# Local attention of a decoder layer: the second 128 queries as two 64-query blocks

### Which function is being tuned?

```python
q, k, v = split(x @ w_qkv.T)          # 4 batches, 256 tokens, 16 heads of 128
q, k = rope(q, k)
valid = (j > i - 64) & (j <= i)       # each query sees itself and 63 keys before it
att = softmax(where(valid, q @ k.T / sqrt(128), -inf))
x = layernorm(x + (att @ v) @ w_o.T)
x = layernorm(x + cross_attention(x, ctx_1024))
x = layernorm(x + dense_and_lora_experts(x))
```

### Which lines change?

The second 128 queries are cut into 64 and 64. Each block has the 128 keys that it can see: queries 128 to 191 have keys 64 to 191 (laid in the order 128 to 191, 64 to 127), queries 192 to 255 have keys 128 to 255. A row of scores is 128 + 128 wide. The two blocks are scored by matmuls with a stationary tile of 64 columns, into partitions 0 to 63 and 64 to 127 of the bank. The transposes are two instead of three, and the zeroed gap in `probs` is gone. The attention product takes three stationary tiles of values instead of two, with 128, 64 and 64 moving columns; the third tile (the halves of the first two, swapped) is made by two more ScalarE copies.

```diff
--- before.py
+++ after.py
@@ -42,8 +42,7 @@
 LAST_IT = HALVES * PASS - 1
 PAIR = 2 * SEQ
 S0 = SEQ // 2
-S1 = SEQ - WINDOW
-SW = S0 + S1
+SW = 2 * S0
 FW = DM + EXPERTS + EXPERTS * RANK
 PIECE = 512
 QK_H0, QK_H1, WV, WO = range(4)
@@ -80,9 +79,9 @@
         qr = sb("qr", [P, 2, PAIR])
         kr = sb("kr", [P, 2, PAIR])
         masked = sb("masked", [P, 2, SW])
-        probs = sb("probs", [P, 2, S0 + SEQ])
+        probs = sb("probs", [P, 2, SW])
         probs_T = sb("probs_T", [P, 2, SW])
-        vals = sb("vals", [P, 2, 2, 2, 2 * HD])
+        vals = sb("vals", [P, 2, 2, 3, 2 * HD])
         head_hi = sb("head_hi", [P, SLOTS, PAIR], F32R)
         head_lo = sb("head_lo", [P, SLOTS, PAIR], F32R)
         energy = sb("energy", [P, BATCH, 2, SEQ])
@@ -386,8 +385,14 @@
                     wait(pe, masked_done, it, slot, 2, b - 1)
                     o = b * SEQ
                     pe.matmul(bank_s[b][:, 0:S0], q[:, o:o + P], k[:, o:o + P], start=True, stop=True)
-                    pe.matmul(bank_s[b][:, S0:SW], q[:, o + P:o + SEQ], k[:, o + WINDOW:o + SEQ],
-                              start=True, stop=True).then_inc(scores_ready, 1)
+                for b in range(2):
+                    o = b * SEQ
+                    third, fourth = o + P, o + P + WINDOW
+                    near = k[:, o + WINDOW:o + P + WINDOW].rearrange("p (a n) -> p a n", a=2)[:, ::-1, :]
+                    pe.matmul(bank_s[b][0:WINDOW, S0:SW], q[:, third:fourth], near,
+                              start=True, stop=True, skip_group_check=True)
+                    pe.matmul(bank_s[b][WINDOW:P, S0:SW], q[:, fourth:o + SEQ], k[:, third:o + SEQ],
+                              start=True, stop=True, skip_group_check=True).then_inc(scores_ready, 1)
 
             def transposes(it, slot):
                 for b in range(2):
@@ -395,8 +400,7 @@
                     wait(pe, t_copied, it, slot, 2, b - 1)
                     t, p = bank_t[b], probs[:, b, :]
                     pe.transpose(t[:, 0:P], p[:, 0:P], ident[:, :])
-                    pe.transpose(t[:, P:2 * P], p[:, P:2 * P], ident[:, :])
-                    pe.transpose(t[:, P + WINDOW:SW], p[:, 2 * P:3 * P], ident[:, :]).then_inc(t_ready, 1)
+                    pe.transpose(t[:, P:SW], p[:, P:SW], ident[:, :]).then_inc(t_ready, 1)
 
             def attend(it, slot):
 
@@ -407,10 +411,13 @@
                     wait(pe, t_copied, it, slot, 2, b + 1)
                     o = b * SEQ
                     v = vals[:, pair, b, :, j * HD:(j + 1) * HD]
-                    pe.matmul(bank_o[:, o:o + P + WINDOW], v[:, 0, :], probs_T[:, b, 0:P + WINDOW],
-                              start=True, stop=False, skip_group_check=True)
-                    pe.matmul(bank_o[:, o + P:o + SEQ], v[:, 1, :], probs_T[:, b, P + WINDOW:SW],
-                              start=False, stop=True, skip_group_check=True).then_inc(o_ready, 1)
+                    third, fourth = P, P + WINDOW
+                    pe.matmul(bank_o[:, o:o + third], v[:, 0, :], probs_T[:, b, 0:third],
+                              start=True, stop=True, skip_group_check=True)
+                    pe.matmul(bank_o[:, o + third:o + fourth], v[:, 2, :], probs_T[:, b, third:fourth],
+                              start=True, stop=True, skip_group_check=True)
+                    pe.matmul(bank_o[:, o + fourth:o + SEQ], v[:, 1, :], probs_T[:, b, fourth:SW],
+                              start=True, stop=True, skip_group_check=True).then_inc(o_ready, 1)
 
             def add_residual(part, bank, stop):
                 return pe.matmul(bank[:, 0:DM], ident[:, :], acc[:, part[0], :], start=False, stop=stop)
@@ -686,7 +693,7 @@
                     dve.reciprocal(rinv[:, b, :], rsum[:, b, :]).then_inc(rinv_done, 1)
                     wait(dve, rinv_done, it, slot, 2, b + 1)
                     dve.tensor_scalar(probs[:, b, 0:S0], probs[:, b, 0:S0], rinv[:, b, 0:1], None, ALU.mult)
-                    dve.tensor_scalar(probs[:, b, P + WINDOW:], probs[:, b, P + WINDOW:], rinv[:, b, 1:2],
+                    dve.tensor_scalar(probs[:, b, S0:SW], probs[:, b, S0:SW], rinv[:, b, 1:2],
                                       None, ALU.mult).then_inc(probs_done, 1)
 
             def head_low(it, slot):
@@ -857,8 +864,6 @@
                 dve.wait_ge(x3_summed, end(part))
                 norm_sums(2, part)
 
-            for b in range(2):
-                dve.memset(probs[:, b, P:P + WINDOW], 0.0).then_inc(zeroed, 1)
             dve.memset(power[:, :], -0.5).then_inc(zeroed, 1)
             split_x_first()
             dve.wait_ge(x_split, 1)
@@ -928,15 +933,17 @@
                     wait(act, t_ready, it, slot, 2, b - 1)
                     act.activation(probs[:, b, 0:S0], masked[:, b, 0:S0], ACT.Exp, bias=nmin[:, b, 0:1],
                                    scale=-1.0, accum_out=rsum[:, b, 0:1])
-                    act.activation(probs[:, b, P + WINDOW:], masked[:, b, S0:SW], ACT.Exp, bias=nmin[:, b, 1:2],
+                    act.activation(probs[:, b, S0:SW], masked[:, b, S0:SW], ACT.Exp, bias=nmin[:, b, 1:2],
                                    scale=-1.0, accum_out=rsum[:, b, 1:2]).then_inc(exp_done, 1)
 
             def copy_values(it, slot):
                 pair, b = divmod(slot, 2)
                 wait(act, v_ready, it, slot, 1, 1)
                 wait(act, o_ready, it, 2 * pair, 2, -4)
-                act.activation(vals[:, pair, b, :, :].rearrange("p m n -> p (m n)"), bank_vy[:, :],
-                               ACT.Copy).then_inc(v_copied, 1)
+                low, high = slice(0, WINDOW), slice(WINDOW, P)
+                act.activation(vals[:, pair, b, 0:2, :].rearrange("p m n -> p (m n)"), bank_vy[:, :], ACT.Copy)
+                act.activation(vals[low, pair, b, 2, :], bank_vy[low, 2 * HD:4 * HD], ACT.Copy)
+                act.activation(vals[high, pair, b, 2, :], bank_vy[high, 0:2 * HD], ACT.Copy).then_inc(v_copied, 1)
 
             def step(it, slot):
                 if present(it, slot, -1):
@@ -1042,7 +1049,7 @@
             weight_high(QK_H0, 0, 0)
             for n in (1, 2, 3):
                 add_bias(n)
-            act.wait_ge(zeroed, 3)
+            act.wait_ge(zeroed, 1)
             all_steps(act, step)
 
             copy_probs(LAST_IT, 2)
@@ -1140,7 +1147,7 @@
                 pool.tensor_tensor(rows(part), rows(part), ff(part)[:, :, 0:DM],
                                    ALU.add).then_inc(base_done, part[1])
 
-            pool.wait_ge(zeroed, 3)
+            pool.wait_ge(zeroed, 1)
             weight_low(QK_H0, 0, 0)
             all_steps(pool, step)
 
@@ -1194,10 +1201,11 @@
     inv_freq = (f32(1.0) / f32(10000.0) ** (np.arange(0, HD, 2, dtype=f32) / f32(HD))).astype(f32)
     angle = inv_freq[:, None] * np.arange(SEQ, dtype=f32)[None, :]
     cos, sin = np.cos(angle).astype(f32), np.sin(angle).astype(f32)
-    query = np.arange(P)[:, None]
-    key0, key1 = np.arange(S0)[None, :], np.arange(WINDOW, SEQ)[None, :]
-    seen = np.concatenate([(key0 <= query) & (key0 > query - WINDOW),
-                           (key1 <= query + P) & (key1 > query + P - WINDOW)], axis=1)
+    row, col = np.arange(P)[:, None], np.arange(S0)[None, :]
+    query = P + row
+    key = np.where((row < WINDOW) & (col >= WINDOW), col, P + col)
+    seen = np.concatenate([(col <= row) & (col > row - WINDOW),
+                           (key <= query) & (key > query - WINDOW)], axis=1)
     expert = np.arange(EXPERTS)
     lay |= {
         "rope_cos": np.tile(np.concatenate([cos, cos]), (1, 2)),
```

### Where does the old version spend its time?

One profiled execution on the slowest core, in us unless ns is written; L12 is line 12 of the kernel. 1 busy time (PEld: TensorE's weight loads), 2 busy tenths in 40 slices (PEclk: granted clock), 3 DMA queues, 4 the chain that ended last, 5 costly groups with the idle time before them and its releaser, 6 DMA issues.

```text
span 339.2 us, 7039 instructions
## 1 busy us (share of the span) xinstructions
PE 320.8 (95%) x2048; PEld 287.2 (85%) x2048; DVE 292.0 (86%) x923; ACT 161.1 (47%) x496; POOL 164.5 (49%) x157
## 2 busy tenths in 40 slices
PE   5799799999999999999999999999999999999894
PEld 2579698999999999999999999999998878987772
DVE  0699999899989998999999989998999999978784
ACT  2486554555555555544444444444444335442351
POOL 0647756566656665654444444444446333413433
PEclk9999989999999999999999999999999999999999
DMA  6905202122211121011010110001101000000002
GB/s 209 407 23 154 81 13 64 62 65 63 62 62 62 62 62 62 31 34 31 31 34 31 33 34 32 31 31 31 31 31 33 0 3 0 1 33 3 0 14 79
DMA packets 9926, 17.98 MB, mean 53 GB/s; under 512 B 1200, under 2 KB 2224, under 8 KB 9776
## 3 DMA queue, kind: packets, MB, share of 16 engines
q1 hardware_dynamic: 9904, 17.71, 15.9%
HBM read 16.66 MB, written 1.05 MB: 52 GB/s over the span
## 4 chain that ended last, share of the span: by engine, by line
DVE 57%; issue 20%; ACT 10%; PE 6%; POOL 2%; DMA 2%; DVEq 1%; ACTq 1%; SPq 1%; POOLq 0%
DVE rope L671 12%; DVE rope L669 11%; DVE rope L670 7%; DVE head_lo L694 6%; ACT probs L929 5%; ACT probs L931 5%; DVE masked L679 3%; DMA stage<-w_qk_dram 2%; DVE stats L769 2%; DVE probs L689 2%; DVE acc L701 2%; DVE rinv L686 2%; DVE acc L779 2%; POOL rstd L1127 1%; DVE probs L688 1%
## 5 line engine op out<-in xcount | busy, mean ns | idle before, releaser
L1085 POOL TENSOR_TENSOR qk_lo<-stage,qk_hi 128x512 fp32r<-128x512 f32 x32 | 41.9, 1311 | 68.5 <-ACT qk_hi L911 68.5
L1092 POOL TENSOR_TENSOR qr<-rope 128x512 f32<-128x512 f32 x32 | 40.7, 1272 | 46.1 <-DVE rope L671 46.1
L929 ACT ACTIVATE probs<-masked,nmin 128x128 f32<-128x128 f32 x64 | 25.3, 395 | 69.2 <-DVE nmin L679 69.2
L1092 POOL TENSOR_TENSOR kr<-rope 128x512 f32<-128x512 f32 x32 | 41.3, 1292 | 25.5 <-DVE rope L671 25.5
L938 ACT ACTIVATE vals<-bank_vy 128x512 f32<-128x512 f32 x32 | 19.1, 596 | 55.0 <-PE bank_vy L344 54.7
L344 PE MATMUL bank_vy<-v_hi,x_hi 128*128 (+1 forms) x128 | 36.8, 288 | 0.8 <-DVE acc L701 0.7
L344 PE MATMUL bank_vy<-o_hi,head_hi 128*128 (+1 forms) x122 | 36.9, 302 | 0.0
L344 PE MATMUL bank_vy<-v_hi,x_lo 128*128 (+1 forms) x128 | 36.2, 282 | 0.0
L344 PE MATMUL bank_vy<-v_lo,x_hi 128*128 (+1 forms) x128 | 36.1, 282 | 0.0
L679 DVE CUSTOM_DVE_ANT_0 masked<-bank_s,mask 128x128 f32<-128x128 f32 (+1 forms) x128 | 34.1, 319 | 2.2 <-issue 1.0
L344 PE MATMUL bank_vy<-o_hi,head_lo 128*128 (+1 forms) x122 | 34.4, 282 | 0.0
(11 more groups left out here) (175 smaller groups left out, 967.2 us busy)
## 6 DMA issues: line engine op xcount, KB each, us to landing
stage<-w_qk_dram SPq DMA_DIRECT2D x32, 256.0 KB, 2.7
stage<-w_v_dram SPq DMA_DIRECT2D x8, 256.0 KB, 3.0
stage<-w_o_dram SPq DMA_DIRECT2D x8, 256.0 KB, 2.8
acc<-x_nat_dram SPq DMA_DIRECT2D x1, 1024.0 KB, 7.7
kr<-ctx_T_dram SPq DMA_DIRECT2D x2, 256.0 KB, 3.3
rope<-x_T_dram SPq DMA_DIRECT2D x1, 512.0 KB, 6.3
energy<-x_T_dram SPq DMA_DIRECT2D x1, 512.0 KB, 5.0
out_dram<-acc SPq DMA_DIRECT2D x2, 256.0 KB, 2.5
```

Source lines behind the costliest of these rows:

```text
L929: act.activation(probs[:, b, 0:S0], masked[:, b, 0:S0], ACT.Exp, bias=nmin[:, b, 0:1], scale=-1.0, accum_out=rsum[:, b, 0:1])
L1085: pool.tensor_tensor(weight_part(piece, it, slot, 1), staged(piece), weight_part(piece, it, slot, 0).bitcast(F32), ALU.subtract).then_inc( ...
L1092: pool.tensor_tensor(dst[:, slot % 2, :], rope[:, n, :], rope[:, n + 1, :], ALU.add).then_inc(rotated, 1)
```

### What were the times without the change?

| | |
|---|---|
| time, median of 3 runs | 341.1 us (340.87 to 341.48) |
| profiled execution, its own time / span | 341.19 us / 339.2 us |
| busy over the span | PE 95%, DVE 86%, ACT 47%, POOL 49% |
| busy in 120 to 150 us | PE 30.00 us, DVE 26.74 us, ACT 15.95 us |
| one step: starts of the `head_lo` subtraction (L694) | 150.81, 159.29, 167.77 us: 8.48 us |
| DVE waits for ACT's exponentials (L686), 150 to 250 us | 5.6 us in 11 waits |
| ACT copies values (L938, 128x512) | 0.60 us each, done as soon as PE has them |
| first value matmul of a step / end of the VectorE addition it waits for (L701) | 202.23 us / 201.87 us |

### What did the forecast say?

PE and VectorE were taken to bound the kernel together; PE's step growing 0.15 to 0.23 us over some 26 steps adds 4 to 6 us, less 1 us where VectorE alone sets the end: 345.0 us, range 336.5 to 348.5.

### Faster or slower?

Slower: a run takes 3.6% more time than it did.

The changed kernel takes 353.5 us (352.8 to 353.7, 4 runs) against 341.0 us; the ratio is 1.0359, with a 95% interval of 1.0330 to 1.0388. The prediction was 345.0 us with 336.5 to 348.5: the side was right, the size was not. The profiled execution took 352.8 us, its span is 350.8 us (339.2 before).

What follows compares the result with a forecast made beforehand.

Steps and rivals of the forecast that it cites:

- That PE and VectorE bound the kernel together: Middle of the kernel: PE issues without a gap, VectorE waits only 0.5 us; the slower after the change sets the step.
- VectorE's own gain: VectorE's masking, normalising and exponential get narrower: some 0.19 us a step, 6 us in 32 steps with PE out of the way.
- The transposes: On PE, two transposes fewer a step save 0.22 us.
- The scores: On PE, six matmuls of 128 columns instead of four: 1.10 to 1.32 us, less if the two 64-column halves overlap.
- The attention product: On PE, each pass needs a 128-column stationary tile: a batch costs 0.66 instead of 0.54 us, 0.23 us more a step.
- the sign it was read from: A load of attention's stationary tile lasts 50 ns longer than a transpose's, taken to mean about 0.11 us a pass.
- ScalarE's two copies: Two extra copies, estimated 0.3 us each, before the copy of transposed probabilities; they eat most of any score-overlap gain.
- Its lower figure for PE's step: Low end of PE's forecast growth of 0.15 to 0.23 us a step, over some 26 PE-bound steps.
- The strongest way to the other side: Value loads hide behind 64-column passes, attention falls 0.2 us, VectorE's 8.3 us sets the step: 336.5 us; faster had 0.32.

### Why was the prediction right in direction and too low in size?

The main cause of the slowdown is TensorE's step, which grew from 8.51 to 9.11 us, in two parts that add up: attention waits for ScalarE behind the two new copies of values, and the attention matmuls of 64 columns cost as much as those of 128. With the copies left out the changed kernel took 342.7 us instead of 353.5 us, with the copies kept and attention in 8 passes of 128 columns a step instead of 12 it took 342.9 us, and with both 335.0 us. So each part is worth about 11 us alone, and together they are worth 18.6 us: once both are gone, VectorE sets the step at 8.3 us and the rest of PE's gain isn't seen.

**That PE and VectorE bound the kernel together**, so that the slower of the two after the change sets the step, held. PE had no gap, and VectorE only its wait for the exponentials. VectorE's own gain, forecast at 0.19 us a step and 6 us in all, came out too: with the two copies and the extra attention passes both left out, VectorE set steps of 8.29 us and the kernel gained 5.7 us. In the changed kernel it shows only in the first steps, up to 72.5 us, where PE still had a lead and the steps were 8.3 us long.

**The transposes**, 0.22 us less a step, measured 0.217 us.

**The scores**, forecast to grow from 1.10 to 1.32 us, or less if the two 64-column halves of the array overlap: the halves overlap fully, each pair of passes starting within 0.01 us, and without the wait the scores take 1.13 us. Eight issue slots of 0.11 us would be 0.88 us; the rest is paid around the change from 128-column to 64-column stationary tiles and back. The load of the first 64-column tile starts 0.54 us after the scores' first matmul, with the matmul that uses it, and not a pass earlier as between tiles of one width. So on PE's own account this term is +0.03 us, not +0.22 us.

**The attention product**, forecast at 0.23 us more a step because each pass waits for the load of its 128-column tile, 0.11 us: the size of that term was right, the sign it was read from was not. The product grew by 0.32 us (1.013 to 1.331 us). Of this 0.24 us are the passes: six a batch, whose loads take 0.67 us from the first to the next batch's, instead of four passes in 0.54 us. With the 64-column passes joined two by two into passes of 128 columns, four passes less a step, attention took 0.45 us less for the same columns streamed. The other 0.08 us, which the prediction had at nothing, is the first load: it starts with its matmul, after the wait, instead of during the scores, and the same 0.08 us came when the two copies alone were added to the kernel before. (Without the copies it stays late, as it then follows 64-column tiles directly.) The prediction had taken the load's rate of 0.11 us from its time in flight, 50 ns longer than that of a transpose's load. But the load of a transpose, 128 columns too, is in flight for 140 ns, hardly longer than that of a 64-column tile with 136 ns, so the time in flight doesn't give the rate; that the value fitted was in part luck. That it is the load which sets the 0.11 us is argued from the rows: the loads of 128-column tiles follow one another at that distance throughout, and two loads of 64-column tiles came 0.05 us apart. A fixed cost of a pass was not tried against it. "TensorE: Matmul & The Clock Gate" of the Trainium skill, section "LDWEIGHTS (loading the stationary operand)", gives a load's time as its columns divided by 1.2, in ns, which is an estimate of 107 ns for 128 columns and 53 ns for 64; the distances from load to load agree with both (0.11 us and 0.05 us).

**ScalarE's two copies are the step that failed.** The prediction put them at 0.3 us each and said that they "eat most of that gain", the gain of overlapping score halves: a cost that could cancel a gain, never exceed it. Its lower figure for PE's step, +0.15 us, leaves them about 0.14 us (an estimate, from its own -0.22 us for the transposes and +0.23 us for attention). The runs showed 0.38 and 0.40 us for the two, from start to start, and a wait of 0.47 us a step (scores to attention 1.60 us with them, 1.13 us without). What was never worked out is the slack, the time that the copy of the transposed probabilities could be late without holding up attention. The trace of the kernel before has it:

```profile
204.36 0.76 ACT L917 ACTIVATE probs_T<-bank_t 128x320 f32<-128x320 f32 x2
```

Attention starts 1.07 us after this copy, at 205.43 us; where it really waits for the copy, with the two copies added to the kernel before, it starts 0.58 us after it. So there was about 0.49 us of slack (an estimate from these two), and 0.78 us of copies went in front of it. In the kernel before the two copies alone made attention wait 0.33 us longer, lengthened the step by 0.41 us and the kernel from 340.7 to 350.1 us. In the changed kernel the wait is 0.47 us, because PE would reach attention earlier: without the copies 3.01 us after the step's first value matmul instead of 3.19 us. With the copies it gets there after 3.47 us, and in the kernel before after 3.52 us. So most of what the transposes gave was lost in the wait. The sum should have been -0.22 + 0.03 + 0.47 + 0.24 + 0.08 = 0.60 us a step; over the 21 steps that PE set this way it is 12.6 us, where 13.0 us were measured, less the 1.8 us gained by 72.5 us.

That it is the place and not the work of the copies is shown by moving them: made after the copies of the transposed probabilities, in the same number and size, they gave a kernel of 343.2 us instead of 353.5 us. Attention then starts 1.13 us after the scores, as without them.

**The strongest way to the other side**, loads hidden behind 64-column passes and a time of 336.5 us, did not come about: nothing hid the loads, as the four passes left out show, 0.11 us each.

### What carries over to other kernels?

Before an instruction is put on an engine that is half idle, look at what stands behind it in that engine's order, and who waits for it: here 0.78 us of copies a step on an engine busy for 47% of the span cost 9.4 us, and in the changed kernel the same copies, two instructions later, took 0.5 us more than none at all. Work out the slack in both directions, with the other engines' times after the change, since a faster waiter turns more of the same delay into idle time (0.33 us of wait became 0.47 us). And when a matmul is split by its moving columns, count passes as well as columns: here a pass of 64 columns on a 128-column stationary tile took the same 0.11 us as one of 128, so the narrower stream saved nothing, while splitting the stationary tile's columns into halves let the halves run side by side.

### What did the runs show of the hardware?

- Two float32 score matmuls on the two 64-column halves of the array, with different moving data, run together: both start within 0.01 us, and such pairs follow each other in 0.11 us, the distance of one 128-column pass. "TensorE: Matmul & The Clock Gate" of the Trainium skill, section "Part 3: Packing small matmuls — row/col tiling", says that with a tile position for each instruction several matmuls run at the same time in one array; the trace agrees.
- Around a change of the stationary tile's width about 0.1 us is lost each way. In the changed kernel the first 64-column matmul starts 0.54 us after the first of four 128-column passes, where 0.44 us are four passes, and without the wait the first attention matmul starts 0.21 us after the last score pass, where 0.11 us is one pass. The cause is open: no run separates the width from what else differs there, such as the order in which the keys are read.
- The first pass after a wait costs 0.08 us more than the others, as its load is not made ahead: two passes took 0.40 us instead of 0.32 us with the two copies added to the kernel before.
- PE's lead over VectorE hid a slower PE loop for some steps: by VectorE's rows those from 47 to 72 us are 8.3 us long and those after it 9.1 us, with the same instructions in both. PE's own steps are 9.2 us long there already (first score matmuls at 58.05 and 67.22 us).
